# TensorE multiplies for nobody while it would wait: 26 extra products in a cross-attention and FFN kernel

## What was changed

The sequence of TensorE gets 26 matmuls of a 128x128 by a 128x512 float32 operand, in six places. They write bank 1 of ps_a or of ps_b, which no instruction reads before it is written again. No other engine waits for them, and only the first ones wait, for the zeroed ks.

```diff
+            ks_wide = ks[:, :, :, :].rearrange("p g j r -> p (g j r)")[:, 0:T]
+            ks_narrow = ks[:, :, :, :].rearrange("p g j r -> p (g j r)")[:, 0:P]
+            w_wide = w[:, 0, WQ:WK + 1, :].rearrange("p n c -> p (n c)")
...
+            def keep_busy(times, home, wide, narrow):
+
+                for _ in range(times):
+                    pe.matmul(home[:, 1, :], narrow, wide, start=True, stop=True)
...
+            pe.wait_ge(ks_zeroed, 2)
+            keep_busy(3, ps_b, ks_wide, ks_narrow)
             pe.wait_ge(centred, 1)
             keys(0)
...
             for hf in range(2):
                 project_rows(x1t, WQ, hf, q_ready, home=ps_b)
+            keep_busy(8, ps_a, w_wide, ident)
             q_transposed(0)
             keys_transposed(0, 0, 4)
+            keep_busy(5, ps_b, w_wide, ident)
             score_units(0, 0, 0, 0, 0, UNITS - 1)
             maxima_transposed(0)
             rounds(one_round)
             last = BLOCKS - 1
             o_transposed(last)
+            keep_busy(1, ps_a, w_wide, ident)
             for hf in range(2):
                 free(hf)
                 out_projection(last, hf)
+            keep_busy(6, ps_a, w_wide, ident)
             pe.wait_ge(xn2_half_ready, 1)
             x2_transposed(last)
+            keep_busy(3, ps_a, w_wide, ident)
             for hf in range(2):
                 ffn_keys(last, hf)
```

## The program it belongs to

```python
# x (4, 1024, 256), context (4, 154, 256), 16 heads of 16 channels, all float32
x = x + attention(layernorm(x), context, Wq, Wk, Wv, Wp, bp, ln_g, ln_b)
#   q = layernorm_per_head(x1 @ Wq.T) * 0.5;  k = layernorm_per_head(ctx @ Wk.T);  v = ctx @ Wv.T
#   softmax(q k^T) v, then @ Wp.T + bp
x = x + ffn(layernorm(x))
#   xr, xk = mixtures of each row and the row before it (mu_r, mu_k)
#   sigmoid(xr @ W_r.T) * (square(relu(xk @ W_k.T)) @ W_v.T)
```

## Where the time went without the edit

| what | before |
|---|---|
| time, median of 3 runs (lowest to highest) | 506.6 us (503.33 to 506.81) |
| time of the profiled execution, and its span | 503.34 us, 501.5 us |
| mean granted TensorE clock of the span | 0.93 |
| TensorE busy, VectorE busy, ScalarE busy | 418.4 us, 327.9 us, 285.6 us |
| TensorE with nothing to run, prologue | 19.5 to 28.1 us and 33.5 to 39.3 us |
| granted clock in the stretches of 22 to 30, 36 to 56 and 56 to 66 us | 0.50, 0.50, 0.99 to 1.00 |
| the same for 478 to 488, 488 to 490, 490 to 498 us | 0.50, 0.62, 1.00 |
| transposes of the queries in the prologue (8), of x2 at the end (8) | 1.96 us, 1.96 us |
| 4 transposes of the last attention output, at clock 1.00 | 0.67 us |
| last half of ks zeroed on VectorE; first context block landed | 3.5 us; 8.06 us |

### Its profile

How to read it: one execution, slowest core, us unless ns; L and a number is a source line. 1 busy time by engine, 2 the same in 40 slices (tenths; PEclk the granted TensorE clock), 3 DMA queues, 4 the chain that set the end, 5 groups by cost and what they waited for, 6 DMA issues and landing times.

```text
span 501.5 us, 6404 instructions
## 1 busy us (share of the span) xinstructions
PE 418.4 (83%) x2096; PEld 266.2 (53%) x2096; DVE 327.9 (65%) x916; ACT 285.6 (57%) x547; POOL 121.2 (24%) x153
## 2 busy tenths in 40 slices
PE   3445888997889999997999899997999899899556
PEld 1333543465375756574566656563667456545434
DVE  5763376459975785479965866589966856642423
ACT  2533354428584687457574776376674966466143
POOL 4033301004532303216421304118231132102200
PEclk9865799799899999999999999998999999889959
DMA  6141005000501141112301150114102141000101
GB/s 226 40 99 28 16 31 128 14 20 26 126 3 44 45 95 35 56 45 45 84 1 45 44 128 3 54 44 103 27 3 85 25 105 44 1 3 1 44 0 42
DMA packets 16516, 25.18 MB, mean 50 GB/s; under 512 B 2244, under 2 KB 8772, under 8 KB 16484
## 3 DMA queue, kind: packets, MB, share of 16 engines
q1 hardware_dynamic: 14436, 18.75, 15.4%
q0 software_dynamic: 1232, 4.20, 2.6%
q10 hardware_dynamic: 816, 1.84, 1.0%
HBM read 7.40 MB, written 4.19 MB: 23 GB/s over the span
## 4 chain that ended last, share of the span: by engine, by line
PE 60%; ACT 15%; DVE 15%; DMA 4%; issue 3%; SPq 2%; POOL 0%; DVEq 0%; POOLq 0%; ACTq 0%
PE ps_w L312 8%; PE ps_b L392 7%; PE ps_w L465 7%; PE ps_o L428 5%; PE ps_o L425 5%; ACT e L684 5%; PE ps_a L413 4%; PE ps_w L305 3%; PE ps_w L352 3%; PE ps_w L321 3%; PE ps_w L323 3%; PE ps_w L322 3%; DVE nmax L967 3%; PE ps_a L417 2%; SPq L249 2%
## 5 line engine op out<-in xcount | busy, mean ns | idle before, releaser
L967 DVE TENSOR_REDUCE nmax<-ps_b 128x2 f32<-128x308 f32 x256 | 110.2, 471 | 49.9 <-PE ps_b L392 46.2
L392 PE MATMUL ps_b<-kb,xq 98*128 98x308 f32 x256 | 86.5, 399 | 15.5 <-DVE nmax L967 7.9
L684 ACT ACTIVATE e<-ps_a 128x512 f32<-128x512 f32 x160 | 84.8, 612 | 10.4 <-PE ps_a L413 5.3
L392 PEld LDWEIGHTS ps_b<-kb,xq 98*128 98x128 f32 x256 | 48.5, 202 | 56.9 <-DVE nmax L967 33.7
L413 PE MATMUL ps_a<-xq,kb 102*128 102x512 f32 x128 | 47.6, 453 | 14.0 <-ACT e L684 9.4
L688 ACT ACTIVATE osb<-ps_o 128x512 f32<-128x512 f32 x32 | 19.1, 597 | 52.8 <-PE ps_o L428 52.8
L465 PE MATMUL ps_w<-xk,w 128*128 128x512 f32 x64 | 37.8, 725 | 6.2 <-DVE ql L902 3.2
L1201 POOL TENSOR_TENSOR qh<-xd,ot 128x1024 fp32r<-128x1024 f32 x7 | 16.5, 2355 | 97.7 <-ACT ot L732 79.1
L1167 POOL TENSOR_TENSOR nm<-mv,minus_one 128x4 f32<-128x4 f32 x17 | 3.3, 196 | 151.5 <-DVE mv L870 151.5
L983 DVE RECIPROCAL rl<-ps_o 128x16 f32<-128x16 f32 x32 | 8.2, 255 | 47.4 <-PE ps_o L436 47.3
L413 PEld LDWEIGHTS ps_a<-xq,kb 102*128 102x128 f32 x128 | 23.0, 193 | 28.7 <-ACT e L684 19.5
(11 more groups left out here) (167 smaller groups left out, 875.9 us busy)
## 6 DMA issues: line engine op xcount, KB each, us to landing
xq<-qh SPq DMA_DIRECT2D x60, 128.0 KB, 2.4
x_in<-x SPq DMA_DIRECT2D x9, 512.0 KB, 3.5
xq<-ql SPq DMA_DIRECT2D x32, 128.0 KB, 2.4
out<-rt POOLq DMA_DIRECT2D x7, 512.0 KB, 3.4
w<-weights ACTq DMA_DIRECT2D x1, 1024.0 KB, 6.8
xq<-ct SPq DMA_DIRECT2D x64, 8.0 KB
cx<-context SPq DMA_DIRECT2D x4, 154.0 KB, 2.7
w<-weights ACTq DMA_DIRECT2D x1, 512.0 KB, 5.2
```

The lines of the kernel that those rows point to most:

```text
L392: pe.matmul(ps_b[:, u % 2, 0:2 * M].rearrange("p (a m) -> p a m", a=2), xq[0:ROW_MAX, par, g, P * j:P * j + P], kb[0:ROW_MAX, t // 2 % 2, ...
L684: nc.scalar.activation(e[:, n % 10, :], ps_a[:, n % 3, :], ACT.Exp).then_inc(e_ready, 1)
L967: dve.tensor_reduce(nmax[:, u // 2, 2 * (u % 2):2 * (u % 2) + 2], ps_b[:, u % 2, 0:2 * M].rearrange("p (a m) -> p a m", a=2), AX_X, ALU.ma ...
```

## Forecast, written ahead of the run

The prediction took latency to bound the kernel where the change acts, with TensorE's chain work at half clock. Gains at full clock summed to 10.6 us, less 1.5 us for costs, giving 497.5 us, between 492.5 and 502.5.

## Timing with the edit

Change in run time: -0.81%.

| what | before | changed |
|---|---|---|
| median of 20 runs (lowest to highest) | 506.59 us (502.82 to 508.54) | 502.0 us (498.09 to 505.09) |
| ratio of the times, 95% interval | 1 | 0.9919 (0.9895 to 0.9944) |
| profiled execution: time, span, mean granted clock | 503.34, 501.5 us, 0.930 | 503.42, 500.3 us, 0.958 |

The change gains 0.8%, some 4.1 us by the ratio (506.6 x 0.0081) and 4.6 by the medians, where 9.1 us were forecast. The two profiled executions took the same time: that of before is one of its fastest, that of the changed kernel is slower than its own median. So the two traces can't be subtracted as wholes; they are compared stretch by stretch. A part of the time also lies outside the span. The time exceeds the span by 1.8 us in all 34 executions of the kernel before whose span is on record, and by 1.8 to 3.5 us, in the median 2.3, in the 20 of the changed kernel.

What follows compares the result with a forecast made beforehand.

Steps and rivals of the forecast that it cites:

- the clock lies on the path where the engine waits for latency: Where the change acts, TensorE waits for VectorE, ScalarE and transfers, and its work on the chain runs at half clock.
- the first keys: Start of the kernel: eight records at full clock take 3.4 us instead of 5.39, a gain of 1.9 us.
- the last FFN keys: End of the kernel: the FFN keys take 3.4 us at full clock instead of 6.62, a gain of 3.2 us.
- the transposes of the queries and of x2: Prologue and end: these transposes run faster at full clock, a gain of 0.9 us each.
- the products cost almost nothing: All places: extra products end before the work behind them is ready; the first three may end at 8.8 instead of 8.2.
- The way to 513 us: Strongest opposite case: clock falls anyway, products at 1.7 us overrun gaps by 5, 5, 2 us; over 1% slower: chance 0.05.
- they fill these gaps, and should hold the clock at 1.00: TensorE's idle gaps: the extra products remove nothing but keep the clock at 1.00, so the work there runs faster.
- two terms of the sum: From 39.3 us: about 2 us from scores, transposes of maxima and first logits, 1.7 from the first weighted values.
- The 1.5 us that it took off: Deduction from the sum for products that end late and a clock that falls later in the first round anyway.
- 0.9 + 3.2 = 4.1 us: End of the kernel: gains of 0.9 us from the transposes of x2 and 3.2 us from the FFN keys.

## Review

### Why the prediction had the direction right and the size wrong

**The main cause of the outcome.** The extra products hold TensorE's granted clock at 1.00 (2.4 GHz) in idle time in which it had fallen to 0.50 (1.2 GHz), and this shortens the latency-bound pieces right behind them. In the prologue they stop 2.4 us ahead of the first scores, the clock falls to 0.50 at 38.4 us, and the first scores, logits and weighted values up to 55 us run at half clock as before. So by the ratios the prologue gave 1.5 us by itself (with its products alone the kernel took 503.52 us against 506.1, ratio 0.9971, interval 0.9939 to 1.0002, so not clear of nothing), the end 2.6 us (with its products alone 503.78 us, 0.9949), together 4.1 us: 502.0 us, ratio 0.9919. When seven products instead of five stood ahead of the first scores, and more between these scores, ahead of the transposes of their maxima and ahead of the first logits, the clock stayed at 1.00 from 38 to 55 us, the first weighted values ended at 51.7 instead of 55.2 us, and the kernel took 496.4 us, ratio 0.9816. The same without the products at the end took 499.78 us, ratio 0.9886: 5.8 us from the prologue instead of 1.5.

**Right: the clock lies on the path where the engine waits for latency.** The forecast took 3.4 us for the first keys and 3.4 for the last FFN keys; they took 3.49 (5.39 before) and 3.67 (6.62). It took 0.9 us off the transposes of the queries and of x2 each; the chain from the transposes of the queries to the first transfer shrank from 2.60 to 1.78 us, and that from the transposes of x2 to the FFN keys from 4.92 to 4.09 us.

**Right: the products cost almost nothing.** The three ahead of the first keys run from 3.56 to 8.43 us, most of them at half clock (their weight loads begin 0.85 us apart), and hold the keys up by 0.24 us (8.43 against 8.19). The eight ahead of the transposes of the queries end 1.7 us before these, the six ahead of the transposes of x2 0.5 us before these, and the three ahead of the FFN keys 0.5 us before these. The way to 513 us, a clock that falls in spite of them while they overrun their gaps by 5, 5 and 2 us, did not come; its sum was off as well, as 12 us more than 506.6 is 518.6.

**Wrong: "they fill these gaps, and should hold the clock at 1.00".** This step carried two terms of the sum, about 2 us for scores, maxima and first logits, and 1.7 for the first weighted values. From the start of the first scores to the end of the first weighted values it took 17.2 us before and 17.3 in the changed kernel: neither term came. Five products end at 35.4 us, and the scores wait until 37.85 for a transfer. With seven products, which leave 0.7 us, the clock still fell, at 41.6 us, amid scores that each wait for VectorE to read a bank, and the stretch took 16.7 us. Only with the waits inside the stretch bridged did it take 13.5 us, in both kernels built so: 3.7 us less than before, as forecast for the two terms together. So the terms were sized well and counted in a kernel that doesn't get them. The forecast judged each gap by whether the products fit in it, and took for granted that the real work behind it keeps the clock, though the profile before showed 0.50 on this same work from 39.3 to 56 us. Without the two terms its sum would have been 5.4 us, and 4.1 were measured. The 1.5 us that it took off for late products and a clock that falls later were less than half of what this fall cost.

The Trainium skill, on the page "TensorE: Matmul & The Clock Gate", section "HAM oscillation — how this bites in real kernels", describes a kernel whose short bursts of matmuls between waits for transfers start at the low clock again and again. The trace agrees in part: the clock was 0.50 from 38.4 us, behind a wait of 2.4 us for a DMA. But that section puts it down to the wait for the transfer, and here the clock also fell, at 41.6 us, when no idle time since 31 us had been over 0.7 us; the measurement decides.

**Wrong in size: what is won early isn't all kept.** A lead of 2.5 us at the first transfer of the queries is 1.5 us at the first scores: the stretch between took 9.6 us instead of 8.6. It took 8.9 to 9.7 us in all five traces with products in the prologue, and 8.6 in both without. Why it took longer was not tried.

**Sized about right: the end.** The forecast had 0.9 + 3.2 = 4.1 us. From GpSimd's last rs, in the last block's layernorm, to the end of the span it is 25.4 us before and 21.7 after, 3.7 us less in the profiled executions, and 2.6 (the end's products alone) to 3.5 us (with and without them, when the scores are bridged) by the times. One reason for the spread may be that the clock without products doesn't always fall at the same point: with the products left out at the end, one execution had 1.00 until 478 us and took 24.0 us for this stretch.

**What stays open.** In rounds 0 and 1 the clock falls again, at points that differ between executions: at 87 us alone in the profiled execution before, at 76 and 86 us in the changed kernel, at about 78 and 88 with the prologue of before and the products at the end. That the prologue's products cause none of it is suggested by that last run, not shown. With the first scores bridged it fell only once there, in both kernels built so; whether the bridge is the reason is not shown. Of the 5.2 us between the changed kernel and the one with bridged scores, 3.5 are seen at 52 us, and the rest may lie there.

The mean clock goes with the scatter of the times in part. Of the 23 executions of before, those of 503 us have 0.927 to 0.930 and those over 508 us 0.921 to 0.924, but the nine from 505 to 507 us have 0.927 to 0.929, hardly less than those of 503. Of the changed kernel, the execution of 498.09 us has 0.975 and that of 504.67 us 0.941, but five of 503.0 to 503.6 us have 0.955 to 0.959, more than the four of 501 to 502 us (0.951 to 0.954). So the clock alone does not explain why two profiles of equal time (503.34 and 503.42 us) stood beside medians 4.6 us apart; a part is time outside the span (3.1 us in that execution of the changed kernel, 1.8 in that of before). The same page of the Trainium skill, section "What's actually happening", says that the gate's window runs freely and that the point at which the clock changes moves from run to run. The traces agree so far: with the same program up to the first scores, and products that end at 35.4 us in both, the clock fell at 38.4 us in the changed kernel and at 37.8 with the prologue's products alone; and at the end it fell 2.8 us behind the last dense work in the kernel before and 3.6 us behind it with the prologue's products alone.

### What to carry to other kernels

Products that nobody reads can pay where a latency-bound stretch has matmuls on its chain and the rows show them at half clock. Here they paid when they went on through the sparse real work up to the dense part, in pieces small enough for its waits: filling only the long idle gaps ahead of it bought 1.5 us, going on through the first scores up to the first logits bought 5.8. Forecast such a change by what clock the real work behind the gap will keep, and compare medians, not two profiles, where the times scatter by 1%.

### What was not expected of the hardware

- The clock fell with TensorE never idle for more than 0.7 us since 31 us and busy 0.70 of 38 to 42 us (seven products ahead of the scores). It did not fall with the same scores and extra products between them, where TensorE was busy 0.84 of 40 to 45 us (scores bridged).
- Once down, it stayed down from 38.4 to about 55.4 us (the changed kernel), though TensorE was busy 0.79 of 45 to 50 and 0.92 of 50 to 52 us; at half clock the same work fills more of the time.
- The idle time between the last dense work and the fall differed: 2.8 us at the end of the kernel before (473.0 to 475.8), and 3.6 us in the same place with the prologue's products alone (474.5 to 478.1).
- The windows show a granted clock of 1.00 from the start of the span, while the first matmuls run at half pace until 11.7 us in the kernel before. The pace of the records tells the clock there, not the windows.
- The time exceeds the span by 1.8 to 1.9 us in the kernel before and in those with products in the prologue alone or at the end alone, and by 1.8 to 3.5 us in those with products in both places. No trace here shows what it is.
